# A fused attention and gated feed-forward layer on eight cores: scores signalled per key block, reciprocals spread by way of DRAM, half-by-half waits, and a plan with other durations

### What does this kernel compute?

```
x: (16, 2048, 1024) f32; weights (1024, 1024); 16 heads of 64
q, k, v = heads(x Wq^T), heads(x Wk^T), heads(x Wv^T)
attn    = softmax(q k^T / 8 + causal mask)
x       = layernorm(x + (attn v) Wo^T)
x_prev  = x shifted by one row, zero first
xr, xk  = mu_r x + (1 - mu_r) x_prev,  mu_k x + (1 - mu_k) x_prev
r       = sigmoid(xr Wr^T);  k_act = relu(xk Wk^T)^2
x       = layernorm(x + r * (k_act Wv^T))
```

### Which lines change?

Each of the two key blocks of a unit gets its own semaphore increment after its scores, and each exponential waits for its own block instead of the unit. Reciprocals no longer go from `rec` to `rb` in eight DMAs of 32 partitions by 256; one DMA (`pack`) writes the four rows of 256 that matter to DRAM (`rscr`), and two DMAs read them back with a partition broadcast, 64 partitions by 512 each; `spread` waits until `pack` has landed. An O item and a gate item (G) wait, in each half of four chunks, only for the scaled pairs or the squares that this half reads. The plan's durations are replaced, it charges TensorE for going between full-width (W), score (S) and 32-column (D) matmuls, and it books the end of the two score blocks apart. The order on all engines is computed anew from this.

```diff
+LATENCY = {"exp": 0.14, "ev": 0.16, "u": 0.15, "eps": 0.15}
+SWITCH = {("W", "S"): 0.15, ("D", "S"): 0.108, ("S", "W"): 0.10, ("S", "D"): 0.096, ("D", "W"): 0.106, ("W", "D"): 0.15}
...
-            self.dma_free = max(self.dma_free, end) + mb / 0.33
-            self.done[key] = self.dma_free + 1.8
+            self.dma_free = max(self.dma_free, end) + mb
+            self.done[key] = max(self.dma_free, end + (0.8 if key[0] == "spread" else 0.2)) + 2.1
         else:
-            self.done[key] = end + 0.1
+            self.done[key] = end + LATENCY.get(key[0], 0.11)
...
-            add(("exp", k), {"ACT": 0.06 + 2 * n / 1150},
-                [("scores", i)] + ([("attended", (k - NP) // 2)] if k >= NP else [])
+            add(("exp", k), {"ACT": 0.175 + 2 * n / 1200},
+                [("scores", k)] + ([("attended", (k - NP) // 2)] if k >= NP else [])
...
-                us = sum(n / 2400 for *_, n in blocks(i)) + 0.15
+                us = SWITCH.get((last, "S"), 0.0)
+                last = "S"
...
+            if what == "S":
+                first, second = [n / 2400 for *_, n in blocks(i)]
+                mid = now + first
...
-        done["mm", item] = end + 0.15
+        done["mm", item] = end + 0.28
...
 (TensorE's program, dense)
-                    if what == "O":
-                        for t in range(NPAIR if g < LAST else NPAIR - 1):
-                            pe.wait_ge(*at["scale", g, t])
-                        if g == LAST:
-                            pe.wait_ge(*at["olast", item[3]])
...
+                for cch in range(4 * half, 4 * half + 4):
+                    if what == "O":
+                        pe.wait_ge(*(at["scale", g, cch] if (g, cch) != (LAST, NPAIR - 1) else at["olast", item[3]]))
                     if what == "G":
-                        for kch in range(NCH):
-                            pe.wait_ge(*at["square", g, part_of(g, item[3]), kch])
-                for cch in range(4 * half, 4 * half + 4):
+                        pe.wait_ge(*at["square", g, part_of(g, item[3]), cch])
...
 (TensorE's program, scores: now inside the loop over the two blocks)
-                mi.then_inc(sem["scores"], 1)
+                    mi.then_inc(sem["scores"], 1)
...
 (ScalarE's program)
-                se.wait_ge(*at["scores", i])
+                se.wait_ge(*at["scores", k])
...
 (SyncE's program)
+            def pack(g, t):
+                n = NPAIR * g + t
+                a = n % NC
+                sy.wait_ge(*at["recip", g, t])
+                if n >= NC:
+                    sy.wait_ge(*at[("spread",) + pair(n - NC)])
+                nc.sync.dma_start(out=rscr[a].rearrange("h (m w) -> (h m) w", w=256),
+                                  in_=rec[a][0:128:32, :]).then_inc(sem[f"pack{a}"], 16)
+
             def spread(g, t):
                 n = NPAIR * g + t
                 a, b = n % NC, n % NB
-                sy.wait_ge(*at["recip", g, t])
+                sy.wait_ge(*at["pack", g, t])
                 if n >= NB:
                     sy.wait_ge(*at[("scale",) + pair(n - NB)])
                 for hh in range(2):
-                    for m in range(2):
-                        r = 64 * hh + 32 * m
-                        for q in (64 * hh, 64 * hh + 32):
-                            nc.sync.dma_start(out=rb[b][q:q + 32, 256 * m:256 * m + 256],
-                                              in_=rec[a][r:r + 32, :]).then_inc(sem[f"spread{a}"], 16)
+                    nc.sync.dma_start(out=rb[b][64 * hh:64 * hh + 64, :],
+                                      in_=rscr[a][hh].partition_broadcast(64)).then_inc(sem[f"spread{a}"], 16)
```

More of the change, by code:

```diff
@@ L231, in best @@
                     continue
-                op[7] = max([0.0] + [self.done[a] for a in op[3]])
+                op[7] = max([0.0] + [self.done[a] for a in op[3]]) + (0.35 if op[2][0] == "w" else 0.0)
             at = max(self.free[e], op[7])
@@ L274, in plan, with switch @@
     s = Schedule()
+    s.free["POOL"], s.free["SP"] = 1.6, 1.1
     done, add = s.done, s.add
     HALF = 0.863
-    copy = {"DVE": 0.70, "ACT": 0.60}
+    copy = {"DVE": 0.70, "ACT": 0.61}
+    mode = ["W"]
+    def switch(to):
+        return SWITCH.get((mode[0], to), 0.0)
     lasts = {"T": [], "R": [], "F": []}
@@ L292, in weight @@
         if USES.index(w) == n:
-            add(("w", n), {"POOL": 0.6}, after, prio=1, mb=2.0,
-                then=lambda: add(("scr",) + w, {"SP": 0.6}, [("w", n)], mb=1.0))
+            add(("w", n), {"POOL": 0.6}, after, prio=1, mb=7.6,
+                then=lambda: add(("scr",) + w, {"SP": 0.55}, [("w", n)], mb=3.3))
         else:
-            add(("w", n), {"POOL": 0.6}, after + [("scr",) + w], prio=1, mb=1.0)
+            add(("w", n), {"POOL": 0.6}, after + [("scr",) + w], prio=1, mb=3.4)
     def after_weight(item):
@@ L304, in xt @@
         if g < G:
-            add(("xt", g), {"POOL": 0.6}, [("mm", XMM[g - 1])] if g > 2 else [("mm", XMM[0])], prio=1, mb=2.0)
+            add(("xt", g), {"POOL": 0.6}, [("mm", XMM[g - 1])] if g > 2 else [("mm", XMM[0])], prio=1, mb=7.6)
     for i in range(4):
@@ L313, in plan @@
                 for qq in range(4):
-                    add(("xtq", qq), {"POOL": 0.55}, [], mb=0.5)
+                    add(("xtq", qq), {"POOL": 0.55}, [], mb=1.9)
             if (n, q) == (2, 0):
-                add(("xt", 1), {"POOL": 0.55}, [], mb=2.0)
-            add(("wq", n, q), {"POOL": 0.55}, [], mb=0.5)
+                add(("xt", 1), {"POOL": 0.55}, [], mb=7.6)
+            add(("wq", n, q), {"POOL": 0.55}, [], mb=1.75)
     every = [("wq", n, q) for n in range(len(START)) for q in range(4)]
     for n in range(len(START)):
-        add(("scr",) + USES[n], {"SP": 0.6}, every, mb=1.0)
+        add(("scr",) + USES[n], {"SP": 0.55}, every, mb=3.6)
     def load_x(g, u):
@@ L324, in load_x @@
                  else ("mm", XMM[g]) if u < 2 else ("mm", OMM[g - 1]))
-        add(("x", g, u), {"SP": 0.6}, [after], mb=0.5)
+        add(("x", g, u), {"SP": 0.4}, [after], mb=2.0)
     def inputs(item, half):
@@ L338, in inputs @@
             return out + [("wq", n, item[2] % 4)]
-        if half:
+        if half and what not in "OG":
             return []
         if what == "O":
-            pairs = [("scale", g, t) for t in range(NPAIR if g < LAST else NPAIR - 1)]
-            return pairs + [("w", n)] + ([("olast", item[3])] if g == LAST else [])
+            pairs = [("scale", g, t) for t in range(4 * half, min(4 * half + 4, NPAIR if g < LAST else NPAIR - 1))]
+            return pairs + [("w", n)] + ([("olast", item[3])] if g == LAST and half else [])
         if what == "T":
@@ L350, in inputs @@
             return [("w", n)] + [("mixr", g, us, ch) for ch in range(NCH)]
-        return [("w", n)] + [("square", g, us, kch) for kch in range(NCH)]
+        return [("w", n)] + [("square", g, us, kch) for kch in range(4 * half, 4 * half + 4)]
     def when(keys):
@@ L367, in dense_finished @@
             elif what == "K":
-                old = ("scores", LASTUNIT[g - 1, item[2]]) if c == 0 and g else None
+                old = ("scores", 2 * LASTUNIT[g - 1, item[2]] + 1) if c == 0 and g else None
             else:
@@ L405, in dense_finished @@
             add(ev, {"DVE": 0.2 + n / 1000, "ACT": 0.18 + n / 1200}, [mm] + old, prio=2 - late)
-            add(("diff",) + item[1:], {"POOL": (0.9 if g < LAST else 0.2) + n / 512}, [ev] + sq + first, prio=4 - 2 * late,
+            add(("diff",) + item[1:], {"POOL": (1.05 if g < LAST else 0.25) + n / 500}, [ev] + sq + first, prio=4 - 2 * late,
                 then=lambda: mixes(g, us, ch))
@@ L459, in store @@
     def store(g, u):
-        add(("y", g, u), {"SP": 0.6}, [("apply", "b", g, u)], mb=0.5,
+        add(("y", g, u), {"SP": 0.4}, [("apply", "b", g, u)], mb=1.6,
             then=(lambda: load_x(g + 1, u)) if g + 1 < LAST else None)
@@ L466, in scores_finished @@
         for k, j, d, q0, n in blocks(i):
-            add(("exp", k), {"ACT": 0.06 + 2 * n / 1150},
-                [("scores", i)] + ([("attended", (k - NP) // 2)] if k >= NP else [])
+            add(("exp", k), {"ACT": 0.175 + 2 * n / 1200},
+                [("scores", k)] + ([("attended", (k - NP) // 2)] if k >= NP else [])
                 + ([("sum", (k - NP) // 2)] if k >= NP and not on_diagonal((k - NP) // 2) else []), prio=1)
         if on_diagonal(i):
-            add(("mask", i), {"DVE": 0.52}, [("exp", 2 * i), ("exp", 2 * i + 1)], prio=0)
+            add(("mask", i), {"DVE": 0.47}, [("exp", 2 * i), ("exp", 2 * i + 1)], prio=0)
         else:
@@ L475, in scores_finished @@
             before = [("sum", i - 1)] if j else [("attended", FIRSTDIAG[divmod(n - 1, NPAIR)])] if n else []
-            add(("sum", i), {"DVE": 1.5 if j else 0.75}, [("exp", 2 * i), ("exp", 2 * i + 1)] + before, prio=2.5)
+            add(("sum", i), {"DVE": 1.6 if j else 0.74}, [("exp", 2 * i), ("exp", 2 * i + 1)] + before, prio=2.5)
         if i == LASTUNIT[LAST, 3]:
```

(69 more changed lines are left out.)

### Where does the old version spend its time?

The page is one execution under the profiler, slowest core; times in us unless marked ns, Lnnn a source line. Parts: engine busy times, 40 slices in busy tenths (PEclk is TensorE's granted clock), DMA queues, the critical chain, the costliest instruction groups (busy, mean ns, idle before and its releaser), DMA issues.

```text
span 1305.2 us, 44125 instructions; the slowest of 8 cores (1298.2 to 1305.2 us)
## 1 busy us (share of the span) xinstructions
PE 1202.2 (92%) x17636; PEld 575.2 (44%) x17636; DVE 847.7 (65%) x1232; ACT 743.9 (57%) x1019; POOL 375.0 (29%) x477
## 2 busy tenths in 40 slices
PE   5999998889979999999998999799998899879996
PEld 1445443334433444445664455344443344334453
DVE  0015477868766777862656476457877687678896
ACT  1246666667666776764334554567766677467231
POOL 4001215321153011551216311432113502143152
PEclk9999998899988999999999999899998899889998
DMA  9985854753622337235673447252371234642203
GB/s 141 191 253 137 202 112 133 167 178 101 224 76 75 115 120 236 71 107 163 202 233 123 143 157 237 72 168 77 131 222 52 91 113 147 203 162 79 109 26 130
DMA packets 55352, 185.17 MB, mean 142 GB/s; under 512 B 11888, under 2 KB 28144, under 8 KB 39920
## 3 DMA queue, kind: packets, MB, share of 16 engines
q0 software_dynamic: 19152, 117.45, 31.4%
q1 hardware_dynamic: 36000, 64.89, 15.6%
HBM read 157.39 MB, written 31.46 MB: 145 GB/s over the span
## 4 chain that ended last, share of the span: by engine, by line
PE 67%; DMA 9%; ACT 5%; issue 5%; SPq 5%; DVE 4%; POOL 3%; ACTq 0%; DVEq 0%; POOLq 0%
PE DB L842 45%; PE S L917 8%; PE PVb L967 8%; SPq L1355 5%; DMA rb<-rec 5%; ACT P L1047 5%; PE S L842 3%; DMA kact<-xt 2%; DMA x<-x 1%; DMA y<-x 1%; PE DB L951 1%; DVE rec L1109 1%; PE DB L901 1%; DVE x L1171 1%; POOL QO L1303 1%
## 5 line engine op out<-in xcount | busy, mean ns | idle before, releaser
L1047 ACT ACTIVATE P<-S 128x1024 bf16<-128x1024 f32 (+3 forms) x640 | 538.5, 894 | 178.3 <-PE S L917 175.7
L842 PE MATMUL DB<-xT,ring 128*32 128x512 bf16 (+1 forms) x3200 | 216.4, 382 | 14.3 <-DMA xT<-xt 11.3
L917 PE MATMUL S<-QO,Kt 64*128 64x512 bf16 (+3 forms) x1280 | 187.5, 360 | 39.0 <-ACT P L1047 37.8
L967 PE MATMUL PVb<-P,Vt 128*32 128x512 bf16 (+3 forms) x2560 | 184.8, 366 | 11.4 <-DVE u_s L1215 9.4
L1303 POOL TENSOR_TENSOR QO<-u_s,rb 128x512 bf16<-128x512 f32 x63 | 84.0, 1333 | 376.1 <-DMA rb<-rec 344.2
L842 PEld LDWEIGHTS DB<-xT,ring 128*32 128x32 bf16 (+1 forms) x3200 | 109.8, 97 | 96.1 <-issue 24.5
L1239 POOL DMA_DIRECT2D ring<-wscr x88 | 51.4, 584 | 319.5 <-PE DB L842 233.6
L917 PEld LDWEIGHTS S<-QO,Kt 64*128 64x128 bf16 x1280 | 49.3, 94 | 187.9 <-issue 186.9
L1128 DVE TENSOR_TENSOR psum<-psum,P 128x1024 bf16<-128x1024 bf16 x144 | 117.7, 818 | 15.0
L1126 DVE TENSOR_TENSOR psum<-psum,P 128x1024 bf16<-128x1024 bf16 x144 | 105.0, 729 | 32.7 <-ACT P L1047 32.1
L842 PE MATMUL DB<-ring,QO 128*32 128x512 bf16 (+1 forms) x1808 | 112.7, 384 | 7.5 <-DVE x L1147 5.3
(11 more groups left out here) (133 smaller groups left out, 1347.0 us busy)
## 6 DMA issues: line engine op xcount, KB each, us to landing
ring<-wscr POOLq DMA_DIRECT2D x88, 1024.0 KB, 6.3
rb<-rec SPq DMA_DIRECT2D x504, 32.0 KB, 3.1
x<-x SPq DMA_DIRECT2D x28, 512.0 KB, 9.4
y<-x SPq DMA_DIRECT2D x28, 512.0 KB, 6.8
wscr<-ring SPq DMA_DIRECT2D x12, 1024.0 KB, 6.1
xT<-xt POOLq DMA_DIRECT2D x6, 1024.0 KB, 12.3
ring<-wq POOLq DMA_DIRECT2D x8, 256.0 KB, 22.0
ring<-wk POOLq DMA_DIRECT2D x8, 256.0 KB, 22.6
```

Source lines behind the costliest of these rows:

```text
L842: mi = nc.tensor.matmul(out=out[r:r + w], lhsT=lhs[:, r:r + w], rhs=rhs, start=(cch == 0), stop=(cch == NCH - 1))
L917: mi = nc.tensor.matmul(out=S[k % 2][:, 512 * hh:512 * hh + n], lhsT=Kt[r, T * t + 128 * j:T * t + 128 * j + 128], rhs=QO[g % 2][r, SPW * ...
L967: mi = nc.tensor.matmul(out=PVb[r:r + 32, q0:SPW], lhsT=Vt[:, D * j + 128 * t + r:D * j + 128 * t + r + 32], rhs=P[:, o:o + n], start=j == ...
L1047: nc.scalar.activation(out=P[:, p0:p0 + 1024].rearrange("p (h w) -> p h w", w=512)[:, :, 0:n], in_=S[k % 2][:].rearrange("p (h w) -> p h w ...
```

### How long did it take before?

| What | Value |
|---|---|
| measured time | 1306.78 us median of 3 (1303.82 to 1307.06) |
| span of the profiled execution, slowest core | 1305.2 us (cores from 1298.2) |
| TensorE busy (matmuls) | 1202.2 us, 92% |
| VectorE, ScalarE, GpSimd busy | 847.7, 743.9, 375.0 us |
| mean granted TensorE clock, core 4 | 0.961 of full speed |
| exponentials (line 1047) | 640 pieces, 538.5 us busy, 894 ns mean, idle before them 178.3 us, 175.7 of it until scores |
| GpSimd's `scale` (line 1303), idle before it until `rb` came | 344.2 us, 45 times |
| DMA `rb<-rec` (line 1355) | 504 issues of 32 KB, median 591 ns to issue, 3.1 us from issue to landing |
| TensorE, first 60 us | busy 44.5 us |

### Did it help?

The kernel now needs 1.6% less time.

The kernel after takes 1286.51 us in the median against 1306.67 us before; the ratio is 0.984, with a 95% interval of 0.9821 to 0.986. Some executions of every kernel here are slower, with a die at a lower granted clock (here one of four, 1475.29 us): medians in us count them, ratios, intervals and profiles leave them out.

The account below looks back on a forecast made before the run. TensorE was taken as the bound, busy 1202.2 of 1305.2 us. About 20 us from the exponential loop, a few from the clock and small gains from spread, half waits and order gave 1285 us, range 1262 to 1308.

Parts of the forecast that it names:

- The loop of scores and exponentials: Where attention runs alone: a signal per block cuts 2.62 us per unit towards 1.94 us, about 20 us in all.
- 34 x 0.6 us is about 20 us: Scores waiting for exponentials: 67 waits, two a unit, make some 34 units, each saving 0.6 us.
- "few microseconds" for the clock: Attention-only stretches: busier TensorE may lift the clock, granted at 0.82 before; a few microseconds gained.
- The spread: Reciprocals through DRAM: SyncE freed some 3 us a pair, but two transfers in series, so small latency gain.
- The half waits: O and gate items waiting only for what each half reads: worth under 1 us.
- The new order: Recomputed order on all engines: may move several microseconds either way, counted as a small gain.
- The rival: DMAs held behind weight loads, late `scale`, `u_s` copies stalling PV, order opening gaps: about 1318 us; chance of slower 0.15.

### Why the time was right and the account of it was not

The main cause of the gain: three small changes of who waits for what, which add up, and not the new order that the plan computed. With the signal per key block, the spread by way of DRAM and the half waits put on the unchanged order of the kernel before, the kernel took 1286.36 us, and the changed kernel 1286.51 us. The order's own worth, with these changes in place, can't be told from zero: the mean of the cores' spans was 1276.1 us on the old order and 1277.9 us on the new one. For the slowest core the interval on the old order, 0.9746 to 0.9968, leaves some 15 us either way.

**The loop of scores and exponentials: mechanism right, size wrong, by a factor of three.** The forecast read that ScalarE idles 0.69 us a unit until the second block's scores are done, and that a signal per block closes this gap. It does: where attention runs alone a unit (two key blocks) went from 2.62 to 1.84 us. The failed step is the sum, "34 x 0.6 us is about 20 us" for 34 units, counted as time off the end. With the signals alone on the old order the kernel took 1300.74 us, 0.51% less, some 6.7 us. The reason is in TensorE's waits, as means over the eight cores of the profiled executions (each core's waits view, summed by what was written and who released it):

| TensorE's time, us | before | signals alone |
|---|---|---|
| scores until exponentials | 35.5 | 25.5 |
| `x` (normalized rows, and banks that the adding of `x` frees) | 15.1 | 17.6 |
| PV until `u_s` copies | 7.7 | 9.7 |
| `xk` (mixed rows) | 3.4 | 5.2 |
| PV until masked `P` | 1.6 | 3.3 |
| all idle time | 100.4 | 98.5 |
| busy | 1200.4 | 1193.9 |

The targeted wait itself fell by 10.0 us, half of what the forecast took off, and 2.5 + 2.0 + 1.8 + 1.7 = 8.0 us came back as waits for other things. That the faster loop merely reached these sooner is the plain reading of the table; no run removes them to show it. What stayed was mostly busy time, 6.5 us for the same matmuls at a higher granted clock (medians of the dies 0.964 and 0.965 before, 0.973 and 0.975 with the signals). So the forecast's "few microseconds" for the clock were the greater part of this term. The Trainium skill, in "Perfetto Trace Analysis", Identifying the Most-Contended Engine, says that the matmuls' busy share is no good measure of how near TensorE is to its limit. The traces agree in so far as the busy time moved by 6.5 us with no matmul added or removed.

**The spread: called a small gain in latency with no cost to TensorE; in the mean over the cores it was worth nearly as much as the signals.** With it alone on the old order the ratio was 0.9971 (0.9928 to 1.0013), not clear of noise on the slowest core, but the mean of the cores' spans fell by 7.0 us, against 8.2 us for the signals alone. Added to the signals it took the kernel from 1300.74 to 1294.19 us, and the mean of the cores' spans down by 7.3 us. The forecast looked at who waits for the scaled pairs (O, 0.8 us) and for the copies behind them (9.4 us), and not at who stands behind the scaling on GpSimd. There the normalization's power had to wait its turn, and the transposes behind it: TensorE's waits for `x` fell from 15.1 to 9.6 us in the mean over the cores, 4.7 us of this at the transposes of normalized rows, and those for copies from 7.7 to 5.1 us. Whether SyncE, free sooner for its other transfers, adds to this was not tested apart. In one place of the kernel before, GpSimd sat idle for 14.10 us until the reciprocals of one multiply came, and a transpose waited 4.91 us in its wake.

**The half waits: put under 1 us.** Alone on the old order they gave 1301.12 us, ratio 0.9965 (0.9945 to 0.9985). In the mean over the cores the waits for squares fell from 2.6 to 0.3 us and those for copies from 7.7 to 5.8 us, with all idle time down 7.2 us. The rest of that is spread over waits of well under 1 us each, and no trace here says how the halves reach them; this stays open.

**The new order: counted as a small gain, shown as none, but tied to the signals.** It exchanges one kind of wait for another. With the three small changes on both, TensorE's waits went, from the old order to the new, from 8.8 to 0.5 us for copies, from 10.7 to 7.1 us for `x` and from 4.7 to 1.2 us for `xk`, and those for exponentials from 23.8 to 38.0 us (45 to 74 times a core); all idle time stayed, 85.0 and 85.8 us in the mean over the cores. So the new order lets attention run alone more often; which of the plan's new durations brings this was not tested. With its signals put back to one per unit, the new order took 1318.56 us, though it kept the spread and the half waits, and the waits for exponentials stood at 56.6 us on the slowest core, against 37.8 us before. That is why this wait reads nearly the same before and after (37.8 and 36.8 us): each loop is shorter, and there are more of them.

**The rival, two DMAs in series that come late and bring the kernel to about 1318 us, did not come about.** From the end of a reciprocal to the start of its multiply the median over all pairs and cores was 9.96 us before and 9.29 us with the spread by way of DRAM on the same order (start of one row minus end of the other, 63 pairs a core). The 1318.56 us above have another cause, the signals taken back.

That the total came out at 1286.5 us, next to the forecast 1285 us, is largely luck: the errors cancelled, about 13 us too much for the signals against some 4 to 7 us too little for the spread and some 4 us too little for the half waits.

### What carries over to other kernels?

A wait that is taken away is worth its length only as far as the next wait is away; sum up what the other inputs of the same engine would allow before pricing it. On an engine that works in program order, look at what stands behind an instruction that waits for a DMA, not only at who reads its result. And when a change alters both the synchronization and a computed order, run the new synchronization on the old order, and the new order with the old synchronization: here the first gave the whole gain, and the second a loss.

### What did the runs show of the hardware that was not expected?

Going through DRAM and back was no slower than eight transfers inside the chip. With only the spread changed, the median time from the end of a reciprocal to the landing of the last transfer for it went from 9.40 to 8.32 us (all pairs and cores). Before, issuing was the longer part of it: the eight issues took 5.53 us of SyncE's time in the median, and the last of them landed 3.82 us after it was issued. The tile's view of the kernel after (duration in ns: least, median, most):

```profile
L1399 SPq DMA_DIRECT2D rb<-rscr x126: 444/571/1912, 95.5 to 1183.4; - x126
L1389 SPq DMA_DIRECT2D rscr<-rec x63: 502/512/618, 93.8 to 1178.0; - x63
```

By medians, SyncE's issuing for the spread fell from 504 x 0.591 = 298 us to 126 x 0.571 + 63 x 0.512 = 104 us, while a transfer into `rb` grew from 32 to 128 KB and its median time to landing only from 3.1 to 3.8 us. The Trainium skill, in "DMA: Bandwidth & Descriptors", Issuing engines are not separate DMA queues, calls the time to initiate a DMA usually small against the DMA itself. For one transfer the trace agrees, 0.591 us of issue against 3.1 us to landing; eight in a row on one engine take 8 x 0.591 = 4.7 us, more than the landing of one.

The clock: in the stretch where attention ran alone TensorE was busy 6.04 of 10 us before and was granted 0.82 of full speed; after, it was busy 7.09 of 10 us and granted 1.00, though 0.83 in a window soon behind it. On the new order with a signal per unit the same kind of stretch was granted 0.86 in one window of 10 us and 0.50, the lower level of 1.2 GHz, in the next, with TensorE busy 6.96 and 8.21 us. The dies' medians fell to 0.951 and 0.953, and TensorE's busy time rose to 1213.4 us in the mean over the cores, for the same matmuls as the 1190.6 us of the kernel after.
